# Reordering the last stage of a routed, gated attention block: all weight folds first, most two-expert slots late

### What is the reference?

```python
x = x + tanh(g_xattn) * cross_attention(ctx, layernorm(x))   # 1601 context rows
xt = layernorm(x)
idx = argmax(xt @ gate_w + gate_b, axis=-1)                  # one expert for each row
all_out = einsum('td,edh->teh', xt, expert_w) + expert_b
sel = all_out taken at idx
x = x + tanh(g_ffn) * (sel @ out_w + out_b)
```

### What was edited?

A list `turns` now gives the order of the slots: 0, then 4 to 17, then 1, 2, 3, then 18. Buffers and banks go by the place n in this order, and all engines follow it. All 16 fold units are issued ahead of the first slot's products, with the transposes of the first two places between them; the first place, mixed slot 0, stands behind the last unit. From the second place on, TensorE waits for all folds. The norms stand earlier on ScalarE and VectorE, and one wait covers the rows of all slots before SyncE loads the first one.

```diff
-        FIRST = NU - 4
+        turns = [0] + list(range(NP, NSL - 1)) + list(range(1, NP)) + [NSL - 1]

 # SyncE
-            sp.wait_ge(middle_row_ready, 1)
+            sp.wait_ge(slot_row_ready, 2)
             sp.wait_ge(sorted_out, 16 * NT)
-            for s in range(NSL):
-                if s == NP:
-                    sp.wait_ge(slot_row_ready, 1)
+            for s in turns:
                 row = nc.sync.value_load(slot_row[0:1, s:s + 1], min_val=0, max_val=EMPTY0)
                 sp.dma_start(srt[:, s, :], sorted_rows[bass.ds(row, P), :]).then_inc(slot_loaded[s], 16)

 # GpSimd
-            for s in range(NSL):
-                pool.wait_ge(o_done, s + 1)
+            for n, s in enumerate(turns):
+                pool.wait_ge(o_done, n + 1)
                 nc.gpsimd.indirect_dma_start(out_rows, ...

 # ScalarE
-            for n in range(3, FIRST):
+            for n in range(3, NU - 3):
                 fold_hi_copy(n)
             slot_norm(0)
-            fold_hi_copy(FIRST)
+            fold_hi_copy(NU - 3)
             slot_hi(0)
+            fold_hi_copy(NU - 2)
             slot_norm(2)
-            fold_hi_copy(FIRST + 1)
             slot_hi(1)
-            fold_hi_copy(FIRST + 2)
-            slot_hi(2)
+            fold_hi_copy(NU - 1)
             slot_norm(4)
-            fold_hi_copy(FIRST + 3)
-            for s in range(3, NSL):
-                slot_hi(s)
-                if s % 2 == 0 and s + 2 < NSL:
-                    slot_norm(s + 2)
+            for n in range(2, NSL):
+                slot_hi(n)
+                if n % 2 and n + 3 < NSL:
+                    slot_norm(n + 3)

 # VectorE
-            for n in range(11, FIRST):
+            for n in range(11, NU - 3):
                 fold_lo_part(n)
             slot_norm(1)
-            fold_lo_part(FIRST)
+            fold_lo_part(NU - 3)
             slot_lo(0)
+            fold_lo_part(NU - 2)
             slot_norm(3)
-            fold_lo_part(FIRST + 1)
             slot_lo(1)
-            slot_sum(0)
-            fold_lo_part(FIRST + 2)
-            slot_lo(2)
-            slot_norm(5)
-            slot_sum(1)
-            fold_lo_part(FIRST + 3)
-            slot_lo(3)
-            for s in range(4, NSL):
-                slot_lo(s)
-                slot_sum(s - 2)
-                if s % 2 == 0 and s + 3 < NSL:
-                    slot_norm(s + 3)
+            fold_lo_part(NU - 1)
+            for n in range(2, NSL):
+                slot_lo(n)
+                slot_sum(n - 2)
+                if n % 2 == 0 and n + 3 < NSL:
+                    slot_norm(n + 3)

 # TensorE
             slot_transposes(0)
-            fold_products(FIRST + 1)
+            fold_products(NU - 2)
             slot_transposes(1)
-            pe.wait_ge(bias_spread, 32)
-            middle_products(0)
-            fold_products(FIRST + 2)
-            slot_transposes(2)
-            middle_products(1)
-            fold_products(FIRST + 3)
-            slot_transposes(3)
-            middle_products(2)
-            slot_transposes(4)
+            fold_products(NU - 1)
             pe.wait_ge(slot_ids_ready, 1)
             ids = [...]
-            slot_transposes(5)
-            middle_products(3)
-            for s in range(NP, NSL):
-                slot_bias(s)
-                if s + 2 < NSL:
-                    slot_transposes(s + 2)
-                slot_products(s)
+            pe.wait_ge(bias_spread, 32)
+            pe.wait_ge(fold_hi_done, 2 * KD)
+            pe.wait_ge(fold_lo_done, 2 * KD)
+            for n in range(NSL):
+                if n == 1:
+                    pe.wait_ge(fold_hi_done, NU)
+                    pe.wait_ge(fold_lo_done, NU)
+                slot_bias(n)
+                if n + 2 < NSL:
+                    slot_transposes(n + 2)
+                slot_products(n)
```

More of the change, by code:

```diff
@@ L258, in bass_flamingo_gated_block @@
         rank_ready, place_added, place_masked, place_ready = sems("rank_ready place_added place_masked place_ready")
-        counts_ready, route_step, slot_ids_ready, middle_row_ready, slot_row_ready, share_ready = sems(
-            "counts_ready route_step slot_ids_ready middle_row_ready slot_row_ready share_ready")
+        counts_ready, route_step, slot_ids_ready, slot_row_ready, share_ready = sems(
+            "counts_ready route_step slot_ids_ready slot_row_ready share_ready")
         z_act, z_dve, zT_ready, zT_hi_done, zT_lo_done, o_ready, o_half, o_done = sems(
@@ L585, in norm2, with slot_norm, slot_hi @@
                                      scale=row[:, R_RS:R_RS + 1]).then_inc(y2_ready, 1)
-            def slot_norm(s):
+            def slot_norm(n):
+                s = turns[n]
                 act.wait_ge(slot_loaded[s], 16)
-                if s >= 4:
-                    act.wait_ge(zT_ready, s - 3)
-                nc.scalar.activation(y2[:, s % 4, :], srt[:, s, 0:D], ACT.Identity, bias=srt[:, s, R_NMR:R_NMR + 1],
+                if n >= 4:
+                    act.wait_ge(zT_ready, n - 3)
+                nc.scalar.activation(y2[:, n % 4, :], srt[:, s, 0:D], ACT.Identity, bias=srt[:, s, R_NMR:R_NMR + 1],
                                      scale=srt[:, s, R_RS:R_RS + 1]).then_inc(z_act, 1)
[L595 to L599, removed]
+            def slot_hi(n):
+                act.wait_ge(zT_ready, n + 1)
+                if n >= 4:
+                    act.wait_ge(o_ready, n - 3)
+                nc.scalar.activation(y2T[:, n % 4, 0, :, :], ps[:, T_BANKS[n % 2], 0:D].rearrange("p (k t) -> p k t", k=KD),
                                      ACT.Copy).then_inc(zT_hi_done, 1)
@@ L874, in route @@
                 nc.vector.scalar_tensor_tensor(out=slot_row[:, 0:NP], in0=upper[:, :], scalar=-float(P),
-                                               in1=first_by_pair[:, 0, :], op0=ALU.add, op1=ALU.add).then_inc(middle_row_ready, 1)
+                                               in1=first_by_pair[:, 0, :], op0=ALU.add, op1=ALU.add).then_inc(slot_row_ready, 1)
                 done(nc.vector.scalar_tensor_tensor(out=lower_n[:, :], in0=upper[:, :], scalar=-float(P), in1=by_pair[:, 1, :],
@@ L910, in route @@
                 nc.vector.tensor_scalar(slot_row[:, NP:NSL], slot_f[:, :], float(EMPTY0), None, ALU.add).then_inc(slot_row_ready, 1)
-                dve.wait_ge(slot_row_ready, 1)
+                dve.wait_ge(slot_row_ready, 2)
                 done(nc.vector.tensor_reduce(slot_f[:, :], ended, AX_X, ALU.add))
@@ L926, in route, with slot_norm, slot_lo, slot_sum @@
                 fold_lo_part(10)
-            def slot_norm(s):
+            def slot_norm(n):
+                s = turns[n]
                 dve.wait_ge(slot_loaded[s], 16)
-                if s >= 4:
-                    dve.wait_ge(zT_ready, s - 3)
-                nc.vector.tensor_scalar(y2[:, s % 4, :], srt[:, s, 0:D], srt[:, s, R_RS:R_RS + 1], srt[:, s, R_NMR:R_NMR + 1],
+                if n >= 4:
+                    dve.wait_ge(zT_ready, n - 3)
+                nc.vector.tensor_scalar(y2[:, n % 4, :], srt[:, s, 0:D], srt[:, s, R_RS:R_RS + 1], srt[:, s, R_NMR:R_NMR + 1],
                                         ALU.mult, ALU.add).then_inc(z_dve, 1)
[L936 to L946, removed]
+            def slot_lo(n):
+                dve.wait_ge(zT_hi_done, n + 1)
+                nc.vector.tensor_tensor(y2T[:, n % 4, 1, :, :], ps[:, T_BANKS[n % 2], 0:D].rearrange("p (k t) -> p k t", k=KD),
+                                        y2T[:, n % 4, 0, :, :], ALU.subtract).then_inc(zT_lo_done, 1)
+            def slot_sum(n):
+                s = turns[n]
+                dve.wait_ge(o_ready, n + 1)
+                if n % 2 == 0:
+                    dve.wait_ge(z_act, n // 2 + 1)
+                bank = ps[:, O_BANKS[n % 2], :]
                 if s < NP:
@@ L990, in _ @@
             route()
-            for n in range(11, FIRST):
+            for n in range(11, NU - 3):
                 fold_lo_part(n)
             slot_norm(1)
-            fold_lo_part(FIRST)
+            fold_lo_part(NU - 3)
             slot_lo(0)
+            fold_lo_part(NU - 2)
             slot_norm(3)
-            fold_lo_part(FIRST + 1)
             slot_lo(1)
-            slot_sum(0)
-            fold_lo_part(FIRST + 2)
-            slot_lo(2)
-            slot_norm(5)
-            slot_sum(1)
-            fold_lo_part(FIRST + 3)
-            slot_lo(3)
-            for s in range(4, NSL):
-                slot_lo(s)
-                slot_sum(s - 2)
-                if s % 2 == 0 and s + 3 < NSL:
-                    slot_norm(s + 3)
-            for s in range(NSL - 2, NSL):
-                slot_sum(s)
+            fold_lo_part(NU - 1)
[4 more added lines that the diff above has]
+                    slot_norm(n + 3)
+            for n in range(NSL - 2, NSL):
+                slot_sum(n)
         @block.tensor
@@ L1219, in _, with slot_transposes, slot_columns, slot_bias @@
             counts()
-            for n in range(6, FIRST + 1):
```

(39 more changed lines are left out.)

### What does the profiler show before the change?

One profiled execution on the slowest core, in us unless ns is written; L12 is line 12 of the kernel. 1 busy time (PEld: TensorE's weight loads), 2 busy tenths in 40 slices (PEclk: granted clock), 3 DMA queues, 4 the chain that ended last, 5 costly groups with the idle time before them and its releaser, 6 DMA issues.

```text
span 221.9 us, 5308 instructions
## 1 busy us (share of the span) xinstructions
PE 204.5 (92%) x1546; PEld 142.8 (64%) x1546; DVE 162.5 (73%) x521; ACT 113.3 (51%) x175; POOL 155.3 (70%) x202
## 2 busy tenths in 40 slices
PE   1989989999999999979999999999999999999960
PEld 1975434444434445858789889989998887556640
DVE  1699586989889989775977866767677876586740
ACT  2266595877778777836234343333435334345410
POOL 2357958989999776794968777888788800337773
PEclk9999999999999999999999999999999999999997
DMA  6999999990000230010023133130400224565221
GB/s 168 373 320 339 320 293 308 322 274 9 0 0 0 73 116 0 3 54 8 12 87 121 38 131 82 60 118 26 135 31 25 75 73 113 132 169 168 89 86 38
DMA packets 24180, 26.57 MB, mean 120 GB/s; under 512 B 2630, under 2 KB 22562, under 8 KB 24164
## 3 DMA queue, kind: packets, MB, share of 16 engines
q1 hardware_dynamic: 22212, 21.88, 33.6%
q0 software_dynamic: 1680, 4.22, 5.2%
q10 hardware_dynamic: 272, 0.26, 0.5%
HBM read 12.65 MB, written 13.76 MB: 119 GB/s over the span
## 4 chain that ended last, share of the span: by engine, by line
PE 65%; DVE 12%; POOL 10%; ACT 4%; issue 4%; DMA 2%; POOLq 1%; DVEq 0%; SPq 0%; ACTq 0%
PE ps L1124 21%; PE ps L1041 20%; PE ps L1100 9%; PE ps L1250 6%; PE ps L1228 2%; DVE smax L724 2%; POOL p_lo L393 2%; DMA xr<-in_x_dram 2%; POOL cT_hi L389 2%; ACT prob L539 2%; PE ps L1241 2%; PE ps L1134 1%; PE ps L1028 1%; DVE stat L658 1%; POOL ow_lo L433 1%
## 5 line engine op out<-in xcount | busy, mean ns | idle before, releaser
L1124 PE MATMUL ps<-cT_hi,p_hi 128*128 128x256 f16 x208 | 56.2, 273 | 1.8 <-POOL cT_lo L466 1.6
L1124 PE MATMUL ps<-cT_hi,p_lo 128*128 128x256 f16 x194 | 52.8, 272 | 0.0
L1124 PE MATMUL ps<-cT_lo,p_hi 128*128 128x256 f16 x194 | 52.8, 272 | 0.0
L495 POOL DMA_INDIRECT out_dram<-p_lo x19 | 18.9, 993 | 22.4 <-DVE p_lo L952 17.2
L539 ACT ACTIVATE prob<-ps,nbias 128x2048 f32<-128x2048 f32 (+1 forms) x13 | 25.6, 1968 | 16.2 <-DVE nbias L727 12.7
L474 POOL TENSOR_SCALAR stage<-stage 128x512 f32<-128x512 f32 x16 | 23.8, 1489 | 13.2 <-ACT p_hi L561 8.5
L724 DVE TENSOR_REDUCE smax<-ps 128x2048 f32 (+2 forms) x12 | 27.5, 2291 | 5.2 <-PE ps L1041 5.1
L1041 PE MATMUL ps<-yT_hi,cT_hi 128*128 128x512 f16 (+1 forms) x104 | 28.7, 379 | 1.4 <-ACT prob L539 1.0
L1041 PE MATMUL ps<-yT_hi,cT_lo 128*128 128x512 f16 (+1 forms) x104 | 28.7, 379 | 0.0
L1041 PE MATMUL ps<-yT_lo,cT_hi 128*128 128x512 f16 (+1 forms) x104 | 28.6, 379 | 0.0
L542 ACT ACTIVATE p_hi<-prob 128x2048 f32 (+2 forms) x13 | 24.8, 1911 | 1.3
(11 more groups left out here) (178 smaller groups left out, 454.4 us busy)
## 6 DMA issues: line engine op xcount, KB each, us to landing
sorted_rows<-empty SPq DMA_DIRECT2D x4, 2201.5 KB, 21.3
stage<-in_L_ffn_expert_w_t_dram SPq DMA_DIRECT2D x8, 512.0 KB, 4.1
p_lo<-sorted_rows SPq DMA_DIRECT2D x19, 129.5 KB, 2.2
xr<-in_x_dram SPq DMA_DIRECT2D x3, 512.0 KB, 6.5
ctx<-in_ctx_dram SPq DMA_DIRECT2D x1, 1536.0 KB
stage<-in_ctx_t_dram SPq DMA_DIRECT2D x1, 768.0 KB, 8.6
stage<-in_ctx_t_dram SPq DMA_DIRECT2D x1, 577.0 KB, 9.5
xr<-in_x_dram SPq DMA_DIRECT2D x2, 256.0 KB, 4.1
```

The source lines that it names most:

```text
L495: nc.gpsimd.indirect_dma_start(out_rows, bass.IndirectOffsetOnAxis(ap=srt_id[:, s, R_ID:R_ID + 1], axis=0), srt[:, s, 0:D], None, bounds_c ...
L1124: ins = nc.tensor.matmul(ps[:, C_BANKS[b], 0:D], left[0:right.shape[0], j, bass.ds(i * P, P)], right, start=j == 0 and m == 0, stop=j == N ...
```

### How fast was the old version?

| what | before |
|---|---|
| median of 3 runs | 223.74 us |
| time of the profiled execution | 223.69 us |
| its span in the profile | 221.9 us |
| TensorE matmul (PE) busy | 204.5 us, 92% |
| VectorE (DVE) busy | 162.5 us, 73% |
| GpSimd (POOL) busy | 155.3 us, 70% |
| ScalarE (ACT) busy | 113.3 us, 51% |
| PE busy from 183 to 197 us, of 14.00 | 13.90 us |
| PE busy from 197 to 215 us, of 18.00 | 17.29 us |
| PE busy from 215 to 221.9 us, of 6.90 | 0.00 us |

### What did the forecast say?

GpSimd's scatters, behind a nearly full TensorE, set the end; TensorE ending near 214.1 plus one 1.30 us scatter step puts the last scatter at 215.4 instead of 217.77, 2.35 us saved: 221.4 us, range 220.8 to 222.5.

### Faster or slower?

The kernel now needs 0.63% less time.

The changed kernel takes 222.48 us (222.37 to 222.52, 4 runs) against 223.86 us (223.57 to 224.24, 4 runs) of the kernel before: a ratio of 0.9937 with a 95% interval of 0.9919 to 0.9954. It is faster by 1.4 us. The kernel before was timed again beside the experiments, with medians of 223.72 and 223.68 us; against these the gain is 1.2 us, as it is between the two profiled executions.

What follows compares the result with a forecast made beforehand.

Steps and rivals of the forecast that it cites:

- the order of the slots carries the gain: Last stage: one-expert slots follow the first slot at once, then three mixed slots; last scatter at 215.4 instead of 217.77 us.
- The gaps that TensorE lost at the handover: TensorE at the handover: gaps of 0.37 us shown and some 0.2 beside it vanish, so it ends near 214.1 us.
- GpSimd catches up at the mixed slots: Near the end: GpSimd, 1.4 us behind after the 14th one-expert slot, catches up as mixed slots cost TensorE 1.94 us each.
- the scatter of the last mixed slot follows its sum at once: Near the end: its 0.97 us sum runs under TensorE's last products, so this scatter starts when TensorE ends, near 214.1 us.
- the step of the train: GpSimd's scatters: 15 steps in 19.49 us, 1.30 us each, also taken between the last two scatters.
- the merged wait delays the loads by 0.1 us at most: Slot loads: they begin at 180.06 us, held by the last scatter into the sorted buffer; the merged wait costs at most 0.1.
- norms, fold copies and splits might crowd the handover: ScalarE and VectorE crowded: first slots wait for splits, 0.9 us three times; TensorE ends near 216.8, time 224.1 us.

### Why was the prediction right in its mechanism and too large in its size?

**The main cause.** The change made the kernel 1.4 us faster (223.86 to 222.48 us) because it feeds GpSimd earlier and lets it catch up before the end. GpSimd issues one indirect DMA for each slot, the scatter of its rows, and needs 1.30 us from one to the next; TensorE delivers a one-expert slot every 1.23 us. Before, 15 one-expert slots stood last, GpSimd ran its scatters without a pause from 198.28 us on, and the last one started at 217.77, 3.1 us after TensorE had finished. After, this train of scatters starts at 192.15, and three mixed slots (rows of two experts, products twice as wide), of which the first two cost TensorE about 2 us each and the third, with no transposes left to do, 1.7 us, stand near the end, so GpSimd has caught up there and the last scatter starts at 216.59. From then on the end hangs on TensorE and the last sums, no longer on the train. This was shown from both sides. With 14 scatters taken out of the kernel before, its last scatter moved from 217.77 to 215.87; with the same 14 taken out of the changed kernel it did not move (216.59 to 216.65). And TensorE made 0.8 us faster in the kernel before, by putting each slot's transposes ahead of its bias product, changed nothing (223.71 against 223.68 us).

**How near the number was.** The forecast was 221.4 us, 2.35 us saved; the measured 222.48 us lies 0.02 us inside the top of the stated range (222.5). That it lies inside is luck; the saving came out at little over half of what the sum gave.

**That the order of the slots carries the gain: right.** With all folds first but the mixed slots ahead of the others, as they were, the time was 223.44 us: 0.3 us of the gain, not 1.4. The gaps that TensorE lost at the handover, from the folds to the one-expert slots, are worth little by themselves.

**That GpSimd catches up at the mixed slots: right.** The forecast had it 1.4 us behind after the 14th one-expert slot and free before the end. In the trace after, the scatter of that slot started 1.93 us after its sum; 0.80 us of this lies between any sum and its scatter, so GpSimd was 1.1 us behind. It idles 0.99 and 0.74 us ahead of the scatters of the last two mixed slots.

**That the scatter of the last mixed slot follows its sum at once: the step that failed.** The forecast let it start near 214.1 us, when the sum ends. It started at 215.30, and that is the whole shortfall of 1.2 us in the start of the last scatter (215.4 forecast, 216.59 measured). Two terms make it up:

- 0.80 us is a delay between a sum and its scatter, which the forecast put at nothing. In all the traces a scatter starts 0.80 us after the end of its sum or 1.29 us after the scatter before it, whichever comes later. In an unbroken train the first of the two has long passed and doesn't show. When the backlog is worked off it decides: 214.50 to 215.30 and 212.78 to 213.58 in the trace after. It does not take an idle GpSimd: at 214.50 the scatter before was still running, until 214.56. The trace of the kernel before had the delay already, at its third mixed slot:

```profile
195.44 0.48 DVE L952 SCALAR_TENSOR_TENSOR p_lo<-ps,share,p_lo 128x256 f32<-128x256 f32 x1
196.72 0.98 POOL L495 DMA_INDIRECT out_dram<-p_lo  x1 [3.21 <-DVE p_lo L952]
```

  That sum ended at 195.92, and its scatter started at 196.72. The forecast took the step of the train, 1.30 us, and left out that working off the backlog brings this delay out. With a mixed slot as the very last one, so that no second scatter follows, the last scatter started 0.80 us after its sum, at 216.28, and the time was 222.21 us.
- 0.40 us is that the last mixed sum itself ended later, at 214.50 instead of 214.1. TensorE ended at 214.43 instead of 214.1, which is 0.33 us, and the sum ended 0.07 us behind it. Two terms were mis-sized at the rows: a mixed slot takes 1.99 us when its bias product stands ahead of the transposes, as the new loop has it, and 1.94 the other way round; and TensorE paused 0.15 us at the third place, where the gaps of the handover, about 0.6 us, were forecast to vanish whole. The three mixed slots that still have transposes to do (the first one and the first two near the end), with 0.05 us more each, and the pause make 0.30 us. This is an estimate; the terms were not measured one by one. With the transposes put first for all slots of the changed kernel the time fell to 221.81 us.

**That the merged wait delays the loads by 0.1 us at most: wrong, at no cost.** The change makes SyncE wait for the row numbers of all slots before the first load. This load started 1.08 us later (181.14 against 180.06): the row numbers were ready at 180.12, and SyncE reads the first one into a register only after that, 0.9 to 1.0 us ahead of the load. With the early load put back the time was 222.56 us, no better than 222.48.

**That norms, fold copies and splits might crowd the handover, the forecast's strongest way to the other side (224.1 us): did not happen.** The one pause, 0.15 us, stands behind the sum of the first mixed slot and not behind a split.

### What carries over to other kernels?

Where an engine off the matrix path takes a little longer for each tile than TensorE does, its backlog grows over the run and the end can hang on it, as it did here: order the tiles so that those dear to TensorE and no dearer to that engine come late, and start its train early. When a backlog is planned away, price what follows it from rows in which that engine had no backlog, not from rows of the unbroken train: here a scatter starts 0.80 us after its sum in the one, and a gap of 0.30 us after the scatter before in the other. Test a limit by speeding up the other engine: putting TensorE's transposes ahead of the bias product gave 0.7 us after the change and nothing before it, and together with a mixed slot as the very last one it gave 221.43 us, where both limits meet.

### What did the runs show of the hardware that was not expected?

A scatter of 128 rows of 1 KB keeps GpSimd 0.98 us by the record, 1.29 us from one to the next, and starts no earlier than 0.80 us behind the sum that it waits for, whether GpSimd is idle then or not. The Trainium skill's page "DMA: Bandwidth & Descriptors", section "Anatomy of one DMA — SWDGE (gpsimd) path", calls descriptor generation small and puts the sequencer's dispatch at about 50 ns. For this indirect form the traces show more on GpSimd: the figures above, which leave out the data's landing, decided the end of the kernel before. Which part of them is the generation of descriptors the traces do not show.

The stretch behind the last scatter's start was 4.1 to 4.2 us in the profiles of all kernels with 19 scatters, and 3.23 and 3.25 us in the two where only five were issued; the nearest that the record shows is the program's closing wait between SyncE's and TensorE's sequencers, 1.5 to 1.8 us in the ones and 0.9 us in the others. The spans of the other runs with five scatters fall into two groups as well: 219.1 and 219.9 us for the kernel before, 219.8 to 219.9 and 220.6 to 220.8 us for the changed one. What decides between the two stays open.
